# Four of a group's twelve key-stacking transfers issued by ScalarE one unit later

## The chip, the cores and the metric

The kernel runs on the 8 cores of one Trainium2 chip, the same program on each, with no traffic between them. Every core takes one query token in eight. The metric is the device time of one execution in microseconds, set by the slowest core.

In the text PE is the matrix engine (TensorE) and PEld its weight loads, ACT is ScalarE, DVE is VectorE, POOL is GpSimd. SP is the engine (SyncE) that in this kernel issues every DMA transfer; SPq in the rows is its queue.

## The reference

For x of 8 x 1024 x 512 (all products in full accuracy; a layer norm without weights):

```python
n   = layernorm(x)                                   # over the last axis
qkv = einsum('bte,fe->btf', n, in_proj_weight)       # 16 heads of 32
s   = where(causal, q @ k.T / sqrt(32), -inf)        # per head
x   = x + (softmax(s) @ v) @ out_proj_weight.T
n2  = layernorm(x)
for each t of the leading axis (8):                  # a recurrence over x's first axis
    f, i = sigmoid(n2[t] @ wf.T + c @ uf.T + bf), sigmoid(n2[t] @ wi.T + c @ ui.T + bi)
    c    = f * c + i * tanh(n2[t] @ wc.T + c @ uc.T + bc)
out = x + tanh(n2 @ wo.T + c_final @ uo.T + bo)
```

## The kernel before

Every float32 operand is split into two float16 parts, a high one and a low one (what the high one leaves), and a product is three matmuls: high by high, high by low, low by high.

Attention is the long middle stage, from about 90 to 665 us of the span. It runs over 32 **groups** n: 8 batches b with four groups of four heads each (g = 0 to 3). A group is eight **units** u, one per tile of 128 keys. In unit u of group n the kernel makes the scores (PE L905, L907), their exponentials on ACT in two forms (L1099 writes the high part, L1102 a float32 copy), their low part on POOL (L1273), and the product with the values three units later (PE L923). In the same eight units it prepares what comes next:

- the keys of group n + 2. PE projects them in two halves (units 0 to 2); ACT copies the high part out of PSUM into the tile `kstage` (L1065, one copy a half, units 0 and 2); DVE makes the low part beside it (L1426, units 1 and 3) and counts it in `k_done`;
- the **stack** of those keys: for each of the four heads the rows of `kstage` (32 high, 32 low) are moved to other partitions of the tile `ks`, as high, high, low on 96 partitions, so that one matmul does all three passes. These are 12 DMA transfers of 64 KB each (L638), all issued by SP right after the second low half (unit 3). Each adds 16 to `k_stacked`;
- the maxima of group n + 1 (PE L869 and L874, DVE L1445, units 1 to 5): the first one, in unit 1, waits until the stack of n + 1, issued in the group before, is complete in `k_stacked`. ACT's first `kstage` copy of the keys n + 2, in unit 0, waits for the same (the tile has one buffer). The negated maxima come into the scores as extra rows of the queries: PE turns them (L887), ACT copies them (L1085, the last thing of unit 7), and the scores of the next group's unit 0 (PE L905) wait for that copy;
- the values of the next batch (two projections a group, copied by ACT in units 4 and 6, L1078) and chunks of the normalised input;
- in groups with b > 0 the tail of the batch before: g = 0 and 1 have the heads' normalisation and the output projection, and g = 1 to 2 the second layer norm, a chain DVE (L1494, L1495), POOL (L1280), DVE (L1500), ACT (L1118), DVE (L1474), and in unit 2 of g = 2 the transposes of its result on PE (L802).

After attention comes the recurrence (725 to 835 us), all on PE, ACT and DVE.

The order of each engine's instructions is written out by hand: `timeline()` makes one list of steps, and `run(...)` lets each engine emit its share of each step in that order. All engines run their list in order; semaphores do the rest. SP's list holds, beside the stacks, the loads of the input (L556, L563), of the recurrence's weights (L573) with the stores of their split parts (L661), and the small stores and loads of the tails. `STACK_DMAS` (L67) is the 12 by which the waits on `k_stacked` count.

Of the kernel before, what the change touches and what calls it, by code (L numbers as in the profile page):

```python
# [28 lines left out]
H, D = 16, 32  # L29
# [4 lines left out]
HG = P // D  # L34
NG = H // HG
GROUPS = B * NG
# [21 lines left out]
K_SLOTS = 3  # L58
# [48 lines left out]
def unit_index(n, u):  # L107
    return n * UNITS + u
# [25 lines left out]
def timeline():  # L134
# [3 lines left out]
    def add(*step):  # L138
        steps.append(step)
# [5 lines left out]
    def second_batch(at):  # L145

        for stage, e in SECOND_AT.get(at, ()):
            add(stage, *(1, e)[:1 if e is None else 2])
# [36 lines left out]
    add("weight_split", 2)  # L185
    add("keys_low", 0, 1)
    add("queries", 0)
    add("weight_low", 2)
    add("shift_rows", 2)
    for pair in range(TT // 2):  # L190
# [12 lines left out]
    for t in range(TT):  # L203
        if t:
            add("values_low", 0, t - 1)
        if t == 6:
            add("max_parts", 0)
        second_batch(t - TT)
        for part in range(2):
            add("values_in", 0, t, part)  # L210
        if t == TT - 1:
            add("max_rows", 0)
        if t == 0:
            add("keys_low", 1, 1)
        if t == 3:
            add("weight_low", 3)
        if 2 <= t <= 4:
            add("max_chunk", 0, 2 * (t - 2))
            add("max_chunk", 0, 2 * (t - 2) + 1)
# [4 lines left out]
    for n in range(GROUPS):  # L224
        b, g = divmod(n, NG)
        for u in range(UNITS):
            if u or n + 2 >= GROUPS:
                add("scores", n, u)
            else:

                add("keys", n + 2, *KEYS_AT[0][0])
                add("scores", n, u)
            if u == 6 and n + 1 < GROUPS:
                add("max_parts", n + 1)
            if n == 0:
                second_batch(u)
            for step in later.get(unit_index(n, u), ()):
                add(*step)


            maxima = [("max_chunk", n + 1, k) for k in MAX_AT.get(u, ())] if n + 1 < GROUPS else []
            if (n, u) == (GROUPS - 3, 3):

                add("keys_low", GROUPS - 1, 1)
            for step in maxima[:1]:
                add(*step)
            if n + 2 < GROUPS:
                for half, part in KEYS_AT.get(u, ())[0 if u else 1:]:
                    add("keys", n + 2, half, part)
            if b + 1 < B:  # L250
                for k, part in VALUES_AT.get(u, ()):
                    add("values_in", b + 1, 2 * g + k, part)
                if (g, u) == (0, 7):
                    add("queries", b + 1)
            for step in maxima[1:]:
                add(*step)

            if u in (1, 3) and n + 2 < GROUPS and (n, u) != (GROUPS - 3, 3):
                add("keys_low", n + 2, u // 2)
            if u in (5, 7) and b + 1 < B:  # L260
                add("values_low", b + 1, 2 * g + u // 6)
            if (g, u) == (1, 0) and b + 1 < B:
                add("queries_low", b + 1)
            for stage, at in TAIL.items():
                if b and (g, u) == at:
                    add(stage, b - 1)
            if u >= LAG:
                add("values", n, u - LAG)
            elif n:
                add("values", n - 1, u - LAG + UNITS)  # L270
                if u == LAG - 1:
                    add("heads_copy", n - 1)
            if u == 7 and n + 1 < GROUPS:
                add("max_rows", n + 1)
            if lows:
                add("piece_low", lows.pop(0))
            if tops and u in TOPS_AT and (n, u) not in TOPS_SKIP:
                add("piece_top", tops.pop(0))
                if not tops:
                    add("piece_reduce")  # L280
                    scale_at = unit_index(n, u) + SCALE_LATER
            elif not tops and unit_index(n, u) == scale_at:
                add("piece_scale")
            elif splits and not tops and unit_index(n, u) > scale_at and u in SPLITS_AT:
                add("piece_high", splits[0])
                lows.append(splits.pop(0))
            for step in ENDING.get((GROUPS - n, u), ()):
                add(*step)
# [61 lines left out]
def build(nc, a):  # L350
    with ExitStack() as ctx:
# [5 lines left out]
        def sem(name):  # L357
            return ctx.enter_context(nc.semaphore(name))
# [67 lines left out]
        ks_v = ks[:, :].rearrange("p (s h t) -> p s h t", s=K_SLOTS, h=HG)  # L426
        v_v = v[:, :].rearrange("p (s t h d) -> p s t h d", s=2, t=TT, h=H)
        pt_v = pt[:, :].rearrange("p (t l h q) -> p t l h q", t=TT, l=HL, h=HG)
        kstage_v = kstage[:, :].rearrange("p (l t) -> p l t", l=HL)
# [45 lines left out]
        first_normed, first_high, first_low, first_turned = sem("first_normed"), sem("first_high"), slots("first_low"), slots("first_turned")  # L475
# [6 lines left out]
        w_in_place, w_high, w_done = sem("w_in_place"), sem("w_high"), sem("w_done")  # L482
        work_ready = sem("work_ready")
        k_high, k_done, k_stacked = sem("k_high"), sem("k_done"), sem("k_stacked")
# [3 lines left out]
        scores_ready, exp_done, p_done, values_done = sem("scores_ready"), sem("exp_done"), sem("p_done"), sem("values_done")  # L488
# [18 lines left out]
        def work(use):  # L507
            return ps[:, bank_of(use), :]
# [22 lines left out]
        def run(stages):  # L531
            for stage, *at in TIMELINE:
                if stage in stages:
                    stages[stage](*at)
# [9 lines left out]
        def _(sp):  # L544
# [81 lines left out]
            def keys_low(n, half):  # L626
                if half == 0:
                    return

                sp.wait_ge(k_done, 2 * n + 2)  # L630
                if n >= K_SLOTS:
                    sp.wait_ge(scores_ready, unit_index(n - K_SLOTS + 1, 0))
                elif n == K_SLOTS - 1:

                    sp.wait_ge(w_done, 3)
                for h in range(HG):
                    for r, l in enumerate((0, 0, 1)):
                        sp.dma_start(ks_v[r * D:(r + 1) * D, n % K_SLOTS, h], kstage_v[h * D:(h + 1) * D, l]  # L638
                                     ).then_inc(k_stacked, 16)

# [367 lines left out]
        def _(act):  # L1008
# [59 lines left out]
            def values_in(b, t, part):  # L1068
# [6 lines left out]
                if b == 1 and t == 0:  # L1075
# [2 lines left out]
                nc.scalar.activation(v_v[:, b % 2, t, :, 0:D], work(use).rearrange("p (h d) -> p h d", h=H), ACT.Copy  # L1078
                                     ).then_inc(v_high, 1)

            def max_rows(n):
                b, g = divmod(n, NG)
                use = USE["max_rows", n]
                filled(use)
                nc.scalar.activation(qs[3 * D:P, b % 2, g], work(use)[3 * D:P, :].rearrange("p (h q) -> p h q", h=HG),  # L1085
                                     ACT.Copy).then_inc(max_in, 1)
# [84 lines left out]
            def output(b):  # L1171
                act.wait_ge(pre_done, b + 1)
                if b >= 2:
                    act.wait_ge(out_done[b % 2], b // 2)
                nc.scalar.activation(h_out[:, b % 2], pre[:, b % 2], ACT.Tanh).then_inc(h_done, 1)  # L1175

            run({"masks": masks, "first_high": first_high_, "first_copy": first_copy,
                 "weight_split": weight_split, "chunk_high": chunk_high, "queries": queries, "keys": keys,
                 "values_in": values_in, "max_rows": max_rows, "scores": scores, "heads_copy": heads_copy,
                 "heads_high": heads_high, "ln2_high": ln2_high, "heads_turn": heads_turn, "ln2_turn": ln2_turn,  # L1180
# [469 lines left out]
```

## Time and profile before

| | |
|---|---|
| median of 3 runs | 861.42 us (856.43 to 869.96) |
| the profiled execution | 857.06 us |
| its span, the slowest cores (2 and 7) | 855.3 us |
| spans of the other cores | 842.6 to 853.3 us |
| granted TensorE clock, the cores | 0.956 to 0.969 of full speed |

The profile shows one execution on its slowest core (core 7). All times in rows are microseconds from the start of its span unless ns is written; 1.8 us lie around the span. A timeline row gives start, duration, engine, line, operation, output and input, and how many like it were merged; in brackets stands the idle time of the engine ahead of it and what ended that.

### The profile page before, as it was taken

The numbers are of one execution on the slowest core, as the hardware profiler recorded it, in microseconds if no ns is written. First come the engines' busy times: TensorE is split into PE (matmuls) and PEld (weight loads), VectorE is DVE, ScalarE is ACT, GpSimd is POOL, SyncE is SP. The second block draws the span as 40 slices with busy tenths as digits, with TensorE's granted clock in tenths as the row PEclk, the third lists the DMA queues.
The fourth block names the chain that finished last, engine by engine and source line by source line (L and its number), as shares of the span: only waits on it lengthen the run. The fifth ranks groups of instructions, "written<-read, shape, count | busy, mean of one in ns | idle before, by whom it ended". The sixth has DMA issues, their size and how long they took to land.

```text
span 855.3 us, 21210 instructions; the slowest of 8 cores (842.6 to 855.3 us)
## 1 busy us (share of the span) xinstructions
PE 746.3 (87%) x8343; PEld 479.3 (56%) x8343; DVE 535.6 (63%) x1229; ACT 467.0 (55%) x941; POOL 379.2 (44%) x369
## 2 busy tenths in 40 slices
PE   1579788899899889979898998999798899999992
PEld 1234445465555446545554554565454478999991
DVE  6775956876775878578569758656445414444447
ACT  3352645665765656667657757676565553223223
POOL 3464635855773755465456737743233320000002
PEclk9679999999999999999999999999899999999997
DMA  8618284556556545656655575544835600300002
GB/s 265 203 44 205 76 189 142 173 159 197 157 175 193 148 151 163 187 155 202 177 162 170 155 191 144 161 135 119 279 100 153 217 2 23 116 2 2 2 3 99
DMA packets 74659, 119.73 MB, mean 140 GB/s; under 512 B 26176, under 2 KB 37440, under 8 KB 72512
## 3 DMA queue, kind: packets, MB, share of 16 engines
q1 hardware_dynamic: 74560, 118.37, 47.4%
q8 instruction: 67, 1.10, 0.5%
q14 instruction: 32, 0.26, 0.1%
HBM read 75.28 MB, written 14.74 MB: 105 GB/s over the span
## 4 chain that ended last, share of the span: by engine, by line
PE 43%; DVE 14%; SPq 14%; DMA 9%; POOL 8%; issue 7%; ACT 5%; ACTq 0%; DVEq 0%; POOLq 0%
PE ps L791 34%; SPq L638 11%; DMA piece<-in_w_ff 3%; POOL xn L1266 3%; PE ps L923 3%; POOL pt L1273 2%; DMA ks<-kstage 2%; PE ps L869 2%; PE ps L905 2%; DVE xt L1407 1%; DMA xt<-in_x_t 1%; DVE stats L1321 1%; DVE unmaxed L1445 1%; DMA xs<-in_x_nat 1%; POOL token_moments L1246 1%
## 5 line engine op out<-in xcount | busy, mean ns | idle before, releaser
L1273 POOL TENSOR_TENSOR pt<-p,pt 128x512 f16<-128x512 f32 (+7 forms) x256 | 203.6, 802 | 255.9 <-ACT p L1102 255.3
L791 PE MATMUL ps<-xn,w_in 128*128 128x512 f16 (+1 forms) x1152 | 217.4, 335 | 7.6 <-DVE xn L1352 5.4
L1445 DVE CUSTOM_DVE_ANT_0 unmaxed<-ps,mask_q 128x512 bf16<-128x512 f32 x192 | 130.6, 687 | 136.6 <-PE ps L869 90.3
L791 PE MATMUL ps<-w_in,xn 128*128 128x512 f16 x768 | 191.3, 389 | 0.9 <-DVE xn L1416 0.9
L1099 ACT ACTIVATE pt<-ps,exp_scale 128x512 f16<-128x512 f32 (+7 forms) x256 | 128.6, 502 | 97.3 <-PE ps L907 97.2
L791 PEld LDWEIGHTS ps<-xn,w_in 128*128 128x128 f16 x1152 | 94.9, 99 | 83.0 <-issue 11.0
L1102 ACT ACTIVATE p<-ps,exp_scale 128x512 f32<-128x512 f32 (+7 forms) x256 | 128.9, 504 | 10.9 <-POOL pt L1273 10.8
L923 PEld LDWEIGHTS ps<-v,pt 128*128 128x128 f16 x2048 | 94.9, 98 | 49.6 <-issue 5.0
L791 PEld LDWEIGHTS ps<-w_in,xn 128*128 128x128 f16 x768 | 69.5, 99 | 85.4 <-issue 21.4
L923 PE MATMUL ps<-v,pt 128*128 128x65 f16 x2048 | 105.3, 194 | 1.5 <-POOL pt L1273 0.7
L905 PE MATMUL ps<-qs,ks 128*128 128x128 f16 (+7 forms) x1024 | 78.5, 196 | 10.1 <-ACT qs L1085 9.2
L1159 ACT ACTIVATE xs<-ps,gate_bias,gate_scale 128x128 f32<-128x128 f32 x96 | 37.2, 457 | 81.0 <-PE ps L791 81.0
L791 PE MATMUL ps<-kstage,w_in 128*128 128x128 f16 x1152 | 69.4, 221 | 0.0
L791 PE MATMUL ps<-v,xn 128*128 128x128 f16 x1152 | 68.4, 219 | 0.0
L869 PE MATMUL ps<-ks,qs 96*128 96x512 f16 x128 | 49.6, 391 | 21.2 <-DMA ks<-kstage 19.9
L905 PEld LDWEIGHTS ps<-qs,ks 128*128 128x128 f16 x1024 | 52.4, 98 | 25.5 <-ACT qs L1085 20.3
L791 PEld LDWEIGHTS ps<-kstage,w_in 128*128 128x128 f16 x1152 | 66.6, 99 | 0.2
L1078 ACT ACTIVATE v<-ps 128x512 f16<-128x512 f32 x64 | 39.3, 613 | 50.1 <-PE ps L791 50.0
L791 PEld LDWEIGHTS ps<-v,xn 128*128 128x128 f16 x1152 | 65.4, 98 | 0.2
L1256 POOL TENSOR_TENSOR xt<-xt,moments 128x1024 f32<-128x1024 f32 x25 | 58.8, 2352 | 13.5 <-DMA moments<-moments_dram 9.7
L1065 ACT ACTIVATE kstage<-ps 128x512 f16<-128x512 f32 x64 | 38.2, 599 | 46.9 <-DMA ks<-kstage 24.5
L1288 POOL TENSOR_TENSOR pt<-pt,xt 128x512 f32<-128x512 f32 x4 | 6.0, 1499 | 129.3 <-ACT xt L1175 129.3
(140 smaller groups left out, 956.9 us busy)
## 6 DMA issues: line engine op xcount, KB each, us to landing
ks<-kstage SPq DMA_DIRECT2D x384, 64.0 KB, 2.0
piece<-in_w_ff SPq DMA_DIRECT2D x64, 256.0 KB, 4.4
xt<-in_x_t SPq DMA_DIRECT2D x26, 512.0 KB, 5.0
xs<-in_x_nat SPq DMA_DIRECT2D x24, 512.0 KB, 5.7
ff_dram<-piece_parts SPq DMA_DIRECT2D x32, 256.0 KB, 3.1
moments<-moments_dram SPq DMA_DIRECT2D x7, 1024.0 KB, 7.3
pt<-in_x_nat SPq DMA_DIRECT2D x8, 512.0 KB, 8.2
xn<-ff_dram SPq DMA_DIRECT2D x4, 1024.0 KB, 10.2
```

The costliest lines, as they stand in the source:

```text
L638: sp.dma_start(ks_v[r * D:(r + 1) * D, n % K_SLOTS, h], kstage_v[h * D:(h + 1) * D, l]).then_inc(k_stacked, 16)
L791: last = nc.tensor.matmul(out, lhs(x, e), rhs(y, e), start=start and e == 0 and k == 0, stop=stop and e == EC - 1 and k == len(PASSES) - 1 ...
L869: nc.tensor.matmul(ps[:, MAXB + count % 2, :], qs[0:3 * D, b % 2, g, h, :], ks_v[0:3 * D, n % K_SLOTS, h, 0:HALF], start=True, stop=True). ...
L905: nc.tensor.matmul(bank[:, h, 0:NQ - u * OWN], ks_v[:, n % K_SLOTS, h, u * P:(u + 1) * P], qs[:, b % 2, g, h, u * OWN:NQ], start=h == 0, s ...
L923: last = nc.tensor.matmul(bank[:, h], pt_v[:, u, l, h, :], v_v[:, b % 2, u, g * HG + h, :], start=(u, h, l) == (0, 0, 0), stop=(u, h, l) = ...
L1065: nc.scalar.activation(kstage_v[:, 0, half * HALF:(half + 1) * HALF], work(use), ACT.Copy).then_inc(k_high, 1)
L1078: nc.scalar.activation(v_v[:, b % 2, t, :, 0:D], work(use).rearrange("p (h d) -> p h d", h=H), ACT.Copy).then_inc(v_high, 1)
L1099: nc.scalar.activation(pt_v[:, u, 0, :, u * OWN:NQ], bank, ACT.Exp, scale=exp_scale[:, 0:1])
L1102: nc.scalar.activation(p32[:, count % 2, :, 0:columns], bank, ACT.Exp, scale=exp_scale[:, 0:1]).then_inc(exp_done, 1)
L1256: nc.gpsimd.tensor_tensor(chunk_at(b, e), chunk_at(b, e), moments_v[:, 0], ALU.subtract).then_inc(centered, 1)
L1273: nc.gpsimd.tensor_tensor(pt_v[:, u, 1, :, u * OWN:NQ], p32[:, count % 2, :, 0:NQ - u * OWN], pt_v[:, u, 0, :, u * OWN:NQ], ALU.subtract). ...
L1445: nc.vector.tensor_tensor_reduce(unmaxed[:, count % 2], ps[:, MAXB + count % 2, :], mask_q[:, half * HALF:(half + 1) * HALF], 1.0, MASKED, ...
```

## The change

Of the 12 transfers of a stack, SP issues the eight that carry the high part (rows r = 0 and 1), where it issued all twelve. The four that carry the low part (r = 2) are issued from ACT's queue in a new step `keys_stack`, with the same waits that SP has. In the loop the step stands at unit 4, behind the values' copy (one unit after SP's part); for groups 0 and 1 it stands in the part ahead of the loop. The counts in `k_stacked` stay as they were.

```diff
@@ timeline(), ahead of the loop
     add("keys_low", 0, 1)
     add("queries", 0)
+    add("keys_stack", 0)
     add("weight_low", 2)
...
         if t == 0:
             add("keys_low", 1, 1)
+        if t == 1:
+            add("keys_stack", 1)
...
@@ timeline(), in the loop
             if u in (1, 3) and n + 2 < GROUPS and (n, u) != (GROUPS - 3, 3):
                 add("keys_low", n + 2, u // 2)
+            if u == 4 and n + 2 < GROUPS:
+                add("keys_stack", n + 2)
             if u in (5, 7) and b + 1 < B:
                 add("values_low", b + 1, 2 * g + u // 6)
...
@@ SP
                 for h in range(HG):
-                    for r, l in enumerate((0, 0, 1)):
+                    for r, l in enumerate((0, 0)):
                         sp.dma_start(ks_v[r * D:(r + 1) * D, n % K_SLOTS, h], kstage_v[h * D:(h + 1) * D, l]
                                      ).then_inc(k_stacked, 16)
...
@@ ACT
+            def keys_stack(n):
+
+                act.wait_ge(k_done, 2 * n + 2)
+                if n >= K_SLOTS:
+                    act.wait_ge(scores_ready, unit_index(n - K_SLOTS + 1, 0))
+                elif n == K_SLOTS - 1:
+                    act.wait_ge(w_done, 3)
+                for h in range(HG):
+                    nc.scalar.dma_start(ks_v[2 * D:3 * D, n % K_SLOTS, h], kstage_v[h * D:(h + 1) * D, 1]
+                                        ).then_inc(k_stacked, 16)
...
-            run({"masks": masks, "first_high": first_high_, "first_copy": first_copy,
+            run({"masks": masks, "keys_stack": keys_stack, "first_high": first_high_, "first_copy": first_copy,
```

## Rows read from the trace of the kernel before

**Rows 1.** The page, busy time and share of the span: PE.

```profile
PE 746.3 (87%) x8343; PEld 479.3 (56%) x8343; DVE 535.6 (63%) x1229; ACT 467.0 (55%) x941; POOL 379.2 (44%) x369
```

**Rows 2.** Who waited for whom, whole span: us in total, times, longest.

```profile
ACT kstage L1065 <- DMA ks<-kstage: 24.5, 12, 5.2
...
PE ps L869 <- DMA ks<-kstage: 19.9, 11, 4.7
...
PE ps L802 <- DVE parts L1474: 9.5, 5, 2.6
...
PE ps L905 <- ACT qs L1085: 9.2, 16, 1.3
```

**Rows 3.** The page, chain that ended last, shares of the span by line.

```profile
PE ps L791 34%; SPq L638 11%; DMA piece<-in_w_ff 3%; POOL xn L1266 3%; PE ps L923 3%; POOL pt L1273 2%; DMA ks<-kstage 2%; PE ps L869 2%; PE ps L905 2%; DVE xt L1407 1%; DMA xt<-in_x_t 1%; DVE stats L1321 1%; DVE unmaxed L1445 1%; DMA xs<-in_x_nat 1%; POOL token_moments L1246 1%
```

**Rows 4.** Timeline of SP's queue: issues around two stacks, and the last stack.

```profile
531.18 0.33 SPq L563 DMA_DIRECT2D xt<-in_x_t  x1
...
532.08 7.95 SPq L638 DMA_DIRECT2D ks<-kstage  x12
540.08 0.56 SPq L563 DMA_DIRECT2D xt<-in_x_t  x1
...
547.88 8.35 SPq L638 DMA_DIRECT2D ks<-kstage  x12
...
655.93 7.32 SPq L638 DMA_DIRECT2D ks<-kstage  x12
```

**Rows 5.** The stack's line L638: issue durations (min/median/max ns), landing.

```profile
L638 SPq DMA_DIRECT2D ks<-kstage x384: 507/575/1674, 47.2 to 662.7; - x192
...
DMA to landing us min/median/max: 1.9/2.0/12.0
```

**Rows 6.** Timeline of PE: first maximum (L869) of a group waiting for the stack.

```profile
212.17 0.39 PE L869 MATMUL ps<-ks,qs 96*128 96x512 f16 x1 [1.57 <-DMA ks<-kstage]
...
286.86 0.39 PE L869 MATMUL ps<-ks,qs 96*128 96x512 f16 x1 [0.70 <-DMA ks<-kstage]
...
369.02 0.61 PE L869 MATMUL ps<-ks,qs 96*128 96x512 f16 x1 [3.23 <-DMA ks<-kstage]
...
425.52 0.39 PE L869 MATMUL ps<-ks,qs 96*128 96x512 f16 x1 [2.44 <-DMA ks<-kstage]
...
524.40 0.39 PE L869 MATMUL ps<-ks,qs 96*128 96x512 f16 x1 [2.51 <-DMA ks<-kstage]
...
617.37 0.61 PE L869 MATMUL ps<-ks,qs 96*128 96x512 f16 x1 [4.74 <-DMA ks<-kstage]
```

**Rows 7.** Timeline of PE: transposes (L802) of the second layer norm, g = 2.

```profile
216.96 0.61 PE L802 MATMUL ps<-ident,parts 128*128 128x128 f16 x8 [1.14 <-DVE parts L1474]
...
292.51 0.61 PE L802 MATMUL ps<-ident,parts 128*128 128x128 f16 x8 [2.00 <-DVE parts L1474]
...
452.42 0.61 PE L802 MATMUL ps<-ident,parts 128*128 128x128 f16 x8 [2.50 <-DVE parts L1474]
```

**Rows 8.** Timeline of ACT, units 4 to 7 of the group at 541 us.

```profile
549.86 0.61 ACT L1078 ACTIVATE v<-ps 128x512 f16<-128x512 f32 x1 [0.37 <-PE ps L791]
550.46 0.42 ACT L1099 ACTIVATE pt<-ps,exp_scale 128x192 f16<-128x192 f32 x1
550.78 0.41 ACT L1102 ACTIVATE p<-ps,exp_scale 128x192 f32<-128x192 f32 x1
552.58 0.37 ACT L1099 ACTIVATE pt<-ps,exp_scale 128x128 f16<-128x128 f32 x1 [1.38 <-PE ps L907]
...
553.87 0.61 ACT L1078 ACTIVATE v<-ps 128x512 f16<-128x512 f32 x1 [0.66 <-PE ps L791]
...
555.52 0.59 ACT L1085 ACTIVATE qs<-ps 32x512 f16<-32x512 f32 x1
```

**Rows 9.** Timeline of PE there: scores of unit 7, then of the next group.

```profile
553.92 0.25 PE L905 MATMUL ps<-qs,ks 128*128 128x16 f16 x4
...
556.16 0.40 PE L905 MATMUL ps<-qs,ks 128*128 128x128 f16 x4 [0.18 <-ACT qs L1085]
```

**Rows 10.** Timeline of ACT ahead of the loop.

```profile
56.08 1.09 ACT L1065 ACTIVATE kstage<-ps 128x512 f16<-128x512 f32 x2 [3.83 <-DMA ks<-kstage]
```

## The prediction

> **What bounds the kernel now.** I read the page's busy shares first: PE is busy 87% of the span, and no other engine over 63% [rows 1]. So a microsecond is won only where PE waits, and the list of who waited for whom says for what. One PE wait belongs to this change: the first maximum of a group (L869) waits for the stacked keys, 11 times, 19.9 us in all [rows 2]. The next two PE waits of the list will matter as well: the transposes of the second layer norm wait for DVE, 9.5 us, and the scores of a new group wait for ACT's copy of the maxima (L1085), 9.2 us in 16 places [rows 2]. ACT's key copy waits for the same stacks, 24.5 us [rows 2].
>
> The chain that ended last gives SP's issues of L638 11% of the span [rows 3], some 94 us. That is not a gain to be had: it is the length of 11 stacks on the chain, and PE works beside nearly all of it. What can come back is the PE idle time, at most 19.9 us, or 2.3%.
>
> Why a stack is late is seen in SP's queue: twelve issues, one behind the other, take 7.3 to 8.4 us [rows 4], and a group lasts some 16 us (the two stacks of one stretch begin 15.8 us apart [rows 4]). An issue has a median of 0.575 us [rows 5]; the stack of 7.32 us gives 0.61 from one to the next, and in the longer ones single issues take up to 1.67 [rows 4, 5]. A transfer lands 2.0 us after its issue [rows 5]. Where SP begins a stack on time, it just meets the next group's unit 1; where SP comes late from other work, PE waits.
>
> **What the change does, part by part.**
>
> *SP's queue.* It loses four issues a group, 4 x 0.61 = 2.45 us. All that is queued behind a stack moves up by that (input chunks L563, pieces L573 and their stores L661); I price this at nothing, since PE's waits don't name them, and POOL and DVE, who use them, have idle time.
>
> *When a stack is complete.* SP's eight end 2.45 us sooner. ACT's four must not be later. In the group at 541 us SP begins at 547.88 [rows 4]; eight issues with the same long one end near 553.8. ACT is at the new step when the values' copy of 549.86 has started, or at the latest when it has ended at 550.47 [rows 8]; four issues end between 552.3 and 552.9. The low half was ready at 547.88, when SP began, so ACT finds its wait on `k_done` fulfilled. In the groups where SP is late, ACT is the earlier one by more. So a stack is complete 2.45 us sooner in all groups.
>
> *What PE gets of it.* Six of the eleven waits are shown [rows 6]; none of the other five is over 2.44. Four of the eleven lie in groups with g = 2: 1.57, 0.70, 3.23 and 2.51 [rows 6], 8.0 us. In these the transposes of the second layer norm come one unit later, and they wait for a chain through DVE, POOL and ACT that doesn't know of the stack. The pairs tell: 1.57 + 1.14, 0.70 + 2.00, 3.23 + nothing, 2.51 + nothing, and in the g = 2 group at 452 us, which had no wait for the stack, nothing + 2.50 [rows 6, 7]. The sum is 2.5 to 3.2 every time. So take the first wait away there, and L802 waits 2.50 in its place: 11.15 before, 4 x 2.50 = 10.0 after, a gain of 1.15.
> The other seven make 19.9 - 8.0 = 11.9 us. The longest, 4.74, keeps 4.74 - 2.45 = 2.3; the others go wholly. That is a gain of 9.6. In none of these groups does a row show another wait close behind, so I count it in full. Together 10.75 us.
>
> *What ACT pays.* This is the open term, since no row shows a DMA issue on ACT. Behind the new step on ACT stand the exponentials of units 5 to 7, the second values' copy and, last, the copy of the maxima (L1085), for which PE waits already by 0.18 in such groups [rows 9]. Until then ACT itself waits 1.38 and 0.66 us for PE [rows 8], 2.04 in all; I find that sum in 15 of the 30 groups of the loop, and 2.3 to 4.1 in the others. The nearest row for an issue is SP's, 0.61 apiece.
> Below: the issues begin when the copy ahead of them has started, at 549.88. They end at 552.35, and the exponential of 550.46 begins 1.9 late. 1.9 is less than 2.04, so L1085 stands where it was, and the cost is nothing. The unit's second exponential ends at 551.19 + 1.9 = 553.1, ahead of the scores of unit 7 (553.92 [rows 9]) that need it.
> Above: they begin when the copy has ended. Then everything is 2.5 late, 0.46 to 0.49 reach L1085 and PE in 15 groups, and with a little in two more it is 7.8 us. I take the lower value, since SP's rows show an issue following what releases it at once, and the issue doesn't need the copy's result; the upper bound stays in the range.
> The cover ends at (2.04 + 0.6) / 4 = 0.66 us an issue. With 0.8 the same replay of the 30 groups costs 10.5 us, the whole gain; with 1.23, double SP's interval, it costs 53.
>
> *Ahead of the loop.* `keys_stack` for group 0 comes behind the copy of the queries; behind it on ACT are the mask copies and the key copy of 56.08, which waited 3.83 us for this very stack [rows 10]. The masks get 2.5 later inside that wait, the stack ends a little sooner; the weights that follow wait for DVE. Nothing. For group 1 the step falls between two values' copies that wait for PE. Nothing.
>
> *Sum.* 857.06 - 10.75 + 0 = 846.3 us for the profiled execution. It lies 4.36 us below the median of the runs (861.42); with that put back, 850.7, so **851 us**.
>
> **The rivals.**
>
> *A. The two queues hold each other up (slower).* For it: an input load of L563 takes SP 0.33 us alone, but 0.56 when it stands right behind a stack [rows 4]. So something behind SP's sequencer is still at work on the transfer before, and consecutive issues are paced by it. If ACT's issues go through the same thing, then while SP still has some five of its eight to go, each of ACT's four takes two turns, 1.23 us. The copy of the maxima gets 2.36 later in the 15 tight groups and 0.3 to 2.4 in the others, 53 us in the replay; the stretched groups swallow most of the stack waits, some 10 us. 857 + 43 = 900, on the runs' scale 905 us. It decides from 0.8 us an issue on. Against it: 0.23 us may belong to SP's own queue, and a load of another kind was measured.
> The Trainium skill (Perfetto Trace Analysis, section DMA Instruction — HWDGE (DVE, Sync)) says that the descriptor generator is shared by the sequencers that issue such transfers, that each locks it, and that the wait for the lock is within the issue's profiled duration. By that rule the time would be this rival's; no run here has had two issuers.
>
> *B. ACT pays about what PE gains (no change).* Issues that begin only after the copy, or cost 0.7 to 0.8: 8 to 10 us against 10.75, so 858 to 862. The bracket above makes this possible with little missing.
>
> *C. Another wait takes the seven places too (no change).* In the g = 2 groups I see that happen; if heads or maxima do the same elsewhere, only 1 to 3 us remain: 858 to 860. Against it: rows there show no wait close behind.
>
> *D. More than the sum (faster by over 2%).* All 19.9 us of stack waits come back and SP's earlier loads take off more; the layer norm's chain would have to move up with PE. 844 or less.
>
> **How the numbers follow.** Forecast (gain of 5 to 14, 847 to 857) 0.50; B and C together 0.18; A 0.25, which with a partly shared resource spreads over 879 to 915; D 0.07. The forecast's own range is 846 to 857. The 8-in-10 range runs from 844 (most of D left out) up to 900 (the upper half of A left out). 2%, about what a measurement of this kernel can tell from no change, is 17 us: under 844 is faster, over 879 slower. So faster 0.07, same 0.68, slower 0.25.
>
> **What the profile after would show.** Right: SP's stacks of eight of some 5 us; ACT's four issues at 0.55 to 0.65 us each within the time of the values' copy and behind it; the waits of L869 for the stack fall from 19.9 to under 5 us; L802 rises by some 5; L905 behind L1085 stays near 9. Wrong: issues of 0.8 us or more on either queue while both issue, ACT's copy of the maxima late in most groups and the wait of L905 in the tens of us (A); stack waits that stay because ACT's four land last (C). If the issue blocks ACT for longer than its own row shows, the gap ahead of the exponential of unit 5 tells it.

## The result, and the profile after

| | before | after |
|---|---|---|
| median | 860.53 us (856.43 to 869.96, 4 runs) | 849.2 us (846.71 to 850.4, 4 runs) |
| profiled execution, and its slowest core's span | 857.06, 855.3 us | 850.06, 848.3 us |
| spans of all cores | 842.6 to 855.3 us | 830.9 to 848.3 us |
| granted clock of the cores | 0.956 to 0.969 | 0.960 to 0.975 |

The ratio is 0.9864 [0.9821, 0.9906]: 1.4% less, within the 2% that the prediction called "same", and 1.8 us from the 851 forecast. On another chip, that of three of the experiments, the changed kernel gave 0.984 [0.9764, 0.9916].

The page after: busy times, and the chain that ended last by line. Lines have moved: L869 is now L874, L874 is L879, L802 is L807, L905 is L910, L1085 is L1101, L1102 is L1118; SP's stack is L643 and ACT's part L1094.

```profile
PE 743.2 (88%) x8343; PEld 476.5 (56%) x8343; DVE 525.0 (62%) x1229; ACT 460.4 (54%) x941; POOL 388.0 (46%) x369
...
PE ps L796 38%; POOL pt L1289 4%; DMA xt<-in_x_t 4%; ACTq L1094 4%; POOL xn L1282 3%; PE ps L928 3%; POOL xt L1272 3%; PE ps L910 2%; SPq L643 2%; ACT p L1118 2%; PE ps L874 2%; DMA ks<-kstage 2%; DVE stats L1337 1%; DMA piece<-in_w_ff 1%; PE ps L879 1%
```

PE's busy time is hardly less than in [rows 1]; the stack on SP has gone from 11% of the chain [rows 3] to 2%, with 4% for ACT's part. What PE waited for in the whole span, on the slowest core after (us in total, times, longest; one line of 19.8 us, ahead of the loop, stands above these and stood in the list before with 19.4):

```profile
PE ps L807 <- DVE parts L1490: 12.5, 7, 2.5
PE ps L910 <- ACT qs L1101: 11.4, 18, 1.7
PE ps L874 <- DMA ks<-kstage: 10.6, 4, 6.9
...
PE ps L910 <- ACT p L1118: 3.8, 5, 1.9
...
PE ps L879 <- DVE mx L1461: 2.9, 4, 1.7
```

Against [rows 2] the stack's 19.9 us in 11 places are 10.6 in 4, one of them 6.9 long; the transposes' wait has grown from 9.5 to 12.5; a wait for ACT's exponentials (L1118) has grown from 0.4 to 3.8. The list before also had a wait that neither [rows 2] nor the prediction takes up, the maxima's (L874) for DVE, which now stands at 2.9:

```profile
PE ps L874 <- DVE mx L1445: 8.2, 6, 3.5
```

The cores of an execution differ, so the comparisons below use the mean over the eight cores of each core's list of PE's waits, 90 to 700 us, in one profiled execution, and, in the column ahead of the ratio, VectorE's own waits for loads that SP issues. Kernels are ordered by how long SP is held per group; the experiments are explained below. Times are us a core. In the profiled executions of "before", "after" and "behind" all cores were granted 0.956 or more; in the others three (eight on ACT), four (four ahead), two (eight ahead) and all eight (sixteen ahead) were granted less than 0.95, and there PE waits less (last section), so these rows are somewhat too low.

| kernel | stack | parts (L807) | maxima (DVE) | queries (ACT) | exponentials (ACT) | DVE for loads | ratio to before |
|---|---|---|---|---|---|---|---|
| eight on ACT, four on SP | 1.3 | 3.5 | 2.4 | 7.8 | 61.1 | 0.2 | 1.0729 |
| after | 8.1 | 12.4 | 3.2 | 10.4 | 3.4 | 11.8 | 0.9864 |
| after, four spare issues ahead of the eight | 9.7 | 8.2 | 4.2 | 9.1 | 2.8 | 14.0 | 0.9845 |
| after, four spare issues behind the eight | 6.1 | 12.1 | 6.5 | 11.8 | 3.6 | 15.8 | 0.9853 |
| after, eight spare issues ahead | 18.7 | 5.4 | 6.5 | 7.5 | 3.1 | 18.2 | 1.0008 |
| before | 18.4 | 7.2 | 7.5 | 9.0 | 0.4 | 20.0 | 1 |
| after, sixteen spare issues ahead | 55.0 | 0.3 | 6.5 | 4.3 | 1.4 | 23.8 | 1.0841 |

All PE waits together are 53.0 us before and 47.3 after: -10.2 for the stack, +5.2 for the parts, +1.4 for the queries, +3.0 for the exponentials, -4.3 for the maxima, -1.9 for their turning (`mparts`), +1.1 for the rest.

Cores ran at different granted clocks, also within one execution, so beside the ratios I also give the mean span of those cores, over all timed executions, that were granted 0.95 to 0.985. The kernel before gives 848.1, 849.5 and 848.7 on the three chips used for the experiments (94, 34 and 82 cores), the changed one 838.4 (26) on the second of them. In the runs of the result it is 840.7 (32), so a difference of 2 us between kernels on different chips says nothing. I call this mean the time at like clock.

### The profile page after: what moved, and what is told of

Read it like the earlier page. It is cut to its first block, busy times and chain, and to the rows that moved or that the text cites. A ratio compares the mean times of both kernels' runs of the same rounds, so it can differ in the third digit from the quotient of the medians.

```text
span 848.3 us, 21240 instructions; the slowest of 8 cores (830.9 to 848.3 us)
## 1 busy us (share of the span) xinstructions
PE 743.2 (88%) x8343; PEld 476.5 (56%) x8343; DVE 525.0 (62%) x1229; ACT 460.4 (54%) x941; POOL 388.0 (46%) x369
## 4 chain that ended last, share of the span: by engine, by line
PE 48%; DVE 11%; POOL 11%; DMA 8%; ACT 7%; issue 7%; SPq 5%; ACTq 4%; DVEq 0%; POOLq 0%
PE ps L796 38%; POOL pt L1289 4%; DMA xt<-in_x_t 4%; ACTq L1094 4%; POOL xn L1282 3%; PE ps L928 3%; POOL xt L1272 3%; PE ps L910 2%; SPq L643 2%; ACT p L1118 2%; PE ps L874 2%; DMA ks<-kstage 2%; DVE stats L1337 1%; DMA piece<-in_w_ff 1%; PE ps L879 1%
## 5 line engine op out<-in xcount | busy, mean ns | idle before, releaser
L1289 POOL TENSOR_TENSOR pt<-p,pt 128x512 f16<-128x512 f32 (+7 forms) x256 | 214.0, 846 | 249.0 <-ACT p L1118 248.9
L796 PE MATMUL ps<-w_in,xn 128*128 128x512 f16 x768 | 189.1, 385 | 0.9 <-DVE xn L1432 0.9
L796 PEld LDWEIGHTS ps<-xn,w_in 128*128 128x128 f16 x1152 | 95.0, 100 | 84.3 <-issue 10.4
L1118 ACT ACTIVATE p<-ps,exp_scale 128x512 f32<-128x512 f32 (+7 forms) x256 | 128.7, 503 | 11.8 <-POOL pt L1289 11.8
L796 PEld LDWEIGHTS ps<-w_in,xn 128*128 128x128 f16 x768 | 69.0, 98 | 84.3 <-issue 17.9
L910 PE MATMUL ps<-qs,ks 128*128 128x128 f16 (+7 forms) x1024 | 78.8, 197 | 15.9 <-ACT qs L1101 11.4
L910 PEld LDWEIGHTS ps<-qs,ks 128*128 128x128 f16 x1024 | 52.1, 98 | 33.8 <-ACT qs L1101 24.9
L1272 POOL TENSOR_TENSOR xt<-xt,moments 128x1024 f32<-128x1024 f32 x25 | 58.7, 2349 | 18.7 <-DMA xt<-in_x_t 10.7
L874 PE MATMUL ps<-ks,qs 96*128 96x512 f16 x128 | 49.1, 387 | 11.1 <-DMA ks<-kstage 10.6
L1282 POOL TENSOR_TENSOR xn<-xt,xn 128x1024 f16<-128x1024 f32 x25 | 55.8, 2233 | 2.2 <-ACT xn L1054 2.2
```

Source lines behind the costliest of these rows:

```text
L796: last = nc.tensor.matmul(out, lhs(x, e), rhs(y, e), start=start and e == 0 and k == 0, stop=stop and e == EC - 1 and k == len(PASSES) - 1 ...
L874: nc.tensor.matmul(ps[:, MAXB + count % 2, :], qs[0:3 * D, b % 2, g, h, :], ks_v[0:3 * D, n % K_SLOTS, h, 0:HALF], start=True, stop=True). ...
L910: nc.tensor.matmul(bank[:, h, 0:NQ - u * OWN], ks_v[:, n % K_SLOTS, h, u * P:(u + 1) * P], qs[:, b % 2, g, h, u * OWN:NQ], start=h == 0, s ...
L1118: nc.scalar.activation(p32[:, count % 2, :, 0:columns], bank, ACT.Exp, scale=exp_scale[:, 0:1]).then_inc(exp_done, 1)
L1272: nc.gpsimd.tensor_tensor(chunk_at(b, e), chunk_at(b, e), moments_v[:, 0], ALU.subtract).then_inc(centered, 1)
L1282: nc.gpsimd.tensor_tensor(xn_v[:, b % 2, 1, e], chunk_at(b, e), xn_v[:, b % 2, 0, e], ALU.subtract).then_inc(xn_done, 1)
```

## The experiments

The theory: PE is released by the landing of the stack's last transfer, SP's line of issues made that late, and ACT has some 2.6 us of cover in unit 4. Rivals: it is the number of queues that counts; it is SP's time behind the stack that counts; ACT pays as much as PE gains.

**Without the low transfers.** The changed kernel, four low transfers left out of every group from the fourth on, and the counts that the waits on `k_stacked` use lowered with them.

```diff
-                for h in range(HG):
+                for h in range(HG if n < K_SLOTS else 0):
                     nc.scalar.dma_start(ks_v[2 * D:3 * D, ...
```

> This kernel leaves out the four low-part transfers of every stack from group 3 on (its output is therefore not the reference's): SP issues its eight, ACT issues none. It prices what ACT pays in the changed kernel (849 us). If the issues on ACT lie in its idle time, as forecast, only the few microseconds that show in the changed kernel's waits can come back (the scores waiting for ACT's exponentials and maxima copy: 15.2 us on the slowest core against 11.5 on the same core before): 844 to 848 us. If ACT pays about what PE gains (rival B), 8 to 10 us come back: 839 to 841 us. If the queues hold each other up, SP's eight issues get shorter than in the changed kernel, median 0.575 instead of 0.592 us.

858.04 us, 0.9891 [0.9859, 0.9922]; at like clock 838.4 (18), 0 to 2 us below the changed kernel. The 1 to 5 us that were expected did not come back in the ratio. The waits show why, if cores of like clock are compared. On the two profiled cores that were granted 0.962 and 0.965, the exponentials cost 0.4 (3.4 in the changed kernel) and the queries 7.6 (10.4), but the parts' wait is 17.0, where the changed kernel has 12.4:

```profile
PE ps L811 <- DVE parts L1496: 17.0, 7, 2.9
```

On four cores granted 0.926 to 0.938 it is 12.8, against 9.5 in the changed kernel at 0.932 to 0.935. What ACT gives back, the transposes' wait takes. So next to nothing that can be measured was left to win by sparing ACT. SP's issues have a median of 575 ns on the slowest core here and 592 on that of the changed kernel, as the expectation's last sentence has it for queues that hold each other up; but these are different cores. On one and the same core (core 2) it is 591 here, 592 in the changed kernel, and 591 before the change.

**ACT's issues without a gain.** The kernel before, with four spare stores of 6 KB from ACT at unit 4.

```diff
+            if u == 4 and n + 2 < GROUPS:
+                add("keys_stack", n + 2)
...
+                for h in range(HG):
+                    nc.scalar.dma_start(spare_dram[n, h], bias...).then_inc(spare_stored, 16)
```

> The kernel before, SP with all twelve, and ACT issues four small spare stores (6 KB each) a group at the place of the new step. It is the price of four issues on ACT alone. If they lie in ACT's idle time: 859 to 863 us, the scores' waits for ACT up by no more than 4 us. If two issuing queues hold each other up (rival A): stacks on SP longer than 8.3 us, 870 us or more. If issues on ACT cost about 0.3 us a group beyond the cover (rival B): 867 to 870 us.

866.8 us, 1.0031 [1.0000, 1.0061], or 851.3 against 848.1 at like clock: ACT's four issues cost 0 to 5 us, with a stack wait of 16.7. SP's stacks of twelve are not longer for it (median over all cores 8.07 us, before 8.03), where rival A wanted more than 8.3. ACT's issues had a median of 468 ns, shorter than the stack's 613, so this is a lower bound for it.

**SP held with stores of 6 KB behind the eight.**

```diff
                         sp.dma_start(ks_v[r * D:(r + 1) * D, ...
+                for h in range(HG):
+                    sp.dma_start(spare_dram[n, h], bias...).then_inc(spare_stored, 16)
```

> The changed kernel, but SP issues four small spare stores (6 KB each, of a tile that nobody changes, to memory that nobody reads) behind its eight, so its queue is as long as in the kernel before while stacks are complete as early as in the changed one. If the gain comes from sooner complete stacks, 849 to 852 us and stack waits of PE near 10 us. If it comes from SP's other transfers going out sooner, 858 to 861 us.

874.53 us, 1.0071 [1.0028, 1.0114]: the gain is gone, and the time is over both expected ranges, though the stack's wait stays at 9.1 us. All its profiled cores were granted 0.925 to 0.936; against the changed kernel's four at 0.932 to 0.935 the mean span is 10.4 us longer and PE's waits are 7.6 longer, 6.0 of them for the maxima. That spoke for the rival of SP's time, and led to the next three, with stores of 4 bytes, so that hardly any bytes come with the issues.

**Four spare stores behind the eight, and four or eight or sixteen ahead of them.** The changed kernel with

```diff
+                for h in range(HG):          # 8 or 16 for the larger doses; behind the loop in one run
+                    sp.dma_start(spare_dram[n, h, 0:1, 0:1], bias[0:1, 0, 0:1]).then_inc(spare_stored, 16)
                 for h in range(HG):
                     for r, l in enumerate((0, 0)):
```

> The changed kernel with the same four spare stores of 4 bytes behind the eight: SP is held as long as before, but the eight land as in the changed kernel. Theory (the stack's landing counts): waits for the stack stay at 5 to 11 us and the ratio at 0.985 to 0.990. Rival (SP's queue behind the stack counts: the earlier run with spare stores of 6 KB each in this place gave 1.007): ratio 1.000 or more, with PE or VectorE waiting longer for what SP loads behind the stack. If this run stays near 0.987 and that one did not, it is the bytes of the 6 KB stores that cost, not SP's time.

> The changed kernel with four spare stores of 4 bytes on SP ahead of each group's eight transfers: twelve issues again, the eight land about 2 us (4 x 0.5) later, hardly any bytes more. Theory (what PE waited for is the landing of the stack, and that is set by the issues ahead of it): the first product's wait for the stack returns to 15 to 20 us, the transposes' wait for the parts falls back to 5 to 9, and the ratio is 1.000 to 1.006 (the gain is gone, ScalarE's part of the price stays). Rival (PE gains because whatever SP issues behind the stack starts sooner): the same ratio as with the four stores behind the eight. Rival (PE gains because ScalarE's four transfers are those that end last, or because two rings carry them): SP's eight still land sooner than twelve, the ratio stays near 0.987.

SP's queue with four ahead (start, duration, line, count):

```profile
547.92 1.13 SPq L646 DMA_DIRECT2D spare_dram<-bias  x4
549.09 5.05 SPq L649 DMA_DIRECT2D ks<-kstage  x8
```

A store of 4 bytes takes less than I had counted, and the cores differ: four hold SP for 1.2 us on the even cores and 1.5 on the odd ones, behind the eight for 1.4 and 1.7 (medians), where 2.0 were expected. Behind the eight: 851.99 us, 0.9853 [0.9772, 0.9935], 839.7 at like clock. Ahead: 851.92 us, 0.9845 [0.9721, 0.9970], 839.1. Neither lost more than 1.4 us beside the changed kernel's 838.4, so with 1.2 to 1.5 us ahead the expected return of the stack's wait failed to come; equal ratios for both places are what the rival of SP's time had forecast. Either two queues were the point, or the places hid the first microsecond, since they wait 1.9 us for the parts anyway. The larger doses tell these two apart.

> The changed kernel with eight spare stores of 4 bytes on SP ahead of each group's eight transfers. Four of them took 1.13 us, so eight take 2.3: the eight transfers land about as late as twelve did before the change. Theory (the stack's landing, not the number of queues, made the gain; with four stores it was not felt, because the places wait 1.9 us for the keys' parts anyway): the wait for the stack goes from 8 us (mean over the cores, changed kernel) to 15 to 19, that for the parts from 12 to 6 to 8, and the ratio to 0.995 to 1.005. Rival (two queues carry the stack side by side, and the four low transfers were the ones that ended last): waits as in the changed kernel, ratio 0.984 to 0.990.

> The same with sixteen spare stores, 4.6 us. Theory: the eight land 2.2 us later than the stack did before the change; nothing hides that any more, so each place pays it in full: the wait for the stack 40 to 70 us, ratio 1.03 to 1.06. Rival (two queues side by side): half of the delay is still hidden, the wait for the stack under 25 us and the ratio under 1.01.

With eight, the spare stores hold SP for 2.5 us on the even cores and 3.2 on the odd ones, and the kernel is where it was before the change: 864.97 us, 1.0008 [0.9956, 1.0059], 848.7 against 848.7 at like clock. Its waits on one core (L881, L886 and L814 are the changed kernel's L874, L879 and L807):

```profile
PE ps L881 <- DMA ks<-kstage: 20.9, 11, 5.7
...
PE ps L886 <- DVE mx L1468: 8.1, 6, 2.8
...
PE ps L814 <- DVE parts L1497: 4.3, 3, 2.0
```

Eleven waits for the stack, as in [rows 2], with two queues still in use. So the queues' number made no gain: what counts is how long SP is held. With sixteen (5.3 us a group on the even cores, 6.4 on the odd ones): 935.15 us, 1.0841 [1.0788, 1.0894], a stack wait of 55 us where theory said 40 to 70, and a ratio above its 1.03 to 1.06. On the even cores, from 0 over 1.2 and 2.5 to 5.3 us of delay, the time at like clock goes 837.3, 838.3, 845.5, 893.3 (the last from six cores): flat as long as the parts' wait covers it, then steeper as more groups come to wait. The odd cores go 839.4, 839.8, 852.0 for 0, 1.5 and 3.2; at sixteen none of them was granted 0.95. There, between 0.92 and 0.95, nine even cores take 898 us and twelve odd ones 931: 1.1 us more in 30 groups is 33, the whole difference. (With four ahead stack and parts together are 17.9 us, after the change 20.5: one wait has only taken the other's place.)

These doses stand ahead of the eight, so they delay the stack and, by the same time, all that SP issues behind it. A hold of 2.5 us behind the eight, by stores of 4 bytes, wasn't run; the 6 KB stores held SP for 2.1 us there, and their bytes came with it. So it is shown that SP's shorter hold made the gain, but not how much of it came by the earlier stack and how much by the earlier loads.

The run with eight keeps ACT's four issues and holds SP about as long as before; it prices ACT's part anew, at 0.1% [-0.4, 0.6], 1 us.

**ACT's step two units later.** Unit 6 for unit 4.

```diff
-            if u == 4 and n + 2 < GROUPS:
+            if u == 6 and n + 2 < GROUPS:
```

> The changed kernel with the step two units later, behind the second values' copy. There ACT has next to no idle time left ahead of the copy of the maxima. If four issues hold ACT's queue for their 2.5 to 2.7 us and are free only for the idle time behind them, the copy of the maxima comes some 2 us late in nearly every group: 885 to 905 us, with the scores' waits for ACT up by 30 us or more. If issues don't hold ACT up at all, only the later stacks count (complete some 0.5 us behind the first maximum in most groups): 855 to 866 us, and the new waits stand at the stack (L874).

910.02 us, 1.0506 [1.0421, 1.0591], at or just over the upper end of the theory's range. The mean wait for the queries has grown fivefold, from 10.4 to 52.2 us, and the stack's is 9.8; on one core:

```profile
PE ps L910 <- ACT qs L1101: 46.6, 26, 3.4
```

**Eight transfers on ACT, four on SP.**

```diff
-                    for r, l in enumerate((0, 0)):
+                    for r, l in enumerate((0,)):
...
+                    for r, l in ((1, 0), (2, 1)):
                         nc.scalar.dma_start(ks_v[r * D:(r + 1) * D, ...
```

> The changed kernel with eight of a group's twelve transfers on ScalarE in place of four, and four on SP. ScalarE's turn of issuing then lasts 8 x 0.61 = 4.9 us where the prediction put the end of its cover at four of 0.66 us. Theory (ScalarE has 2.6 us of cover in this unit): 2.2 us per group come through in most of the 30 groups, the wait for the queries 40 to 65 us, ratio 1.03 to 1.06. Rival (ScalarE's issuing runs beside its own copies and exponentials and costs it nothing): the wait for the queries stays near 10 us, the ratio at or under 0.987.

928.98 us, 1.0729 [1.0656, 1.0801]. ACT's timeline in one group, and PE's waits on that core:

```profile
547.15 0.61 ACT L1083 ACTIVATE v<-ps 128x512 f16<-128x512 f32 x1 [0.68 <-PE ps L796]
547.22 5.24 ACTq L1095 DMA_DIRECT2D ks<-kstage  x8
552.56 0.42 ACT L1116 ACTIVATE pt<-ps,exp_scale 128x192 f16<-128x192 f32 x1 [4.80 <-issue]
```

```profile
PE ps L910 <- ACT p L1119: 65.7, 29, 5.1
```

The cover is as the prediction had it, the place is not. 65.7 us in 29 places are 2.3 us each, and eight issues of 0.61 less 2.6 of cover are 2.3; but the wait stands at the scores that need the exponentials of unit 5, and not at the copy of the maxima, where the expectation had it. Nearly all of it comes through, 60 us at like clock (898.1 against 838.4), over the expected range; that the stack's wait fell to 1.3 us gave back little.

**The layer norm's turn moved, alone and with the late weight load.** The step `ln2_turn` is the transposes L807 of the second layer norm's result; the expectations call it the turn "for the next keys" and what it waits for the keys' parts, but these are the parts of that result.

```diff
-        "ln2_turn": (2, 2)}
+        "ln2_turn": (2, 3)}
...
-ENDING = {(6, 0): (("load_ff", 0),), ...
+ENDING = {(6, 5): (("load_ff", 0),), ...
```

> The changed kernel with the first of the two further moves alone: the layer norm's second turn for the next keys at (2, 3) in place of (2, 2). Theory (after the change the wait for the keys' parts stands in the place of the stack's, 12 us a core): that wait falls to 2 to 4 us, the one for the stack stays at 6 to 9, ScalarE takes part of the gain back (queries 13 to 17 us in place of 10), ratio 0.977 to 0.984. Rival (in the run of both moves the weight load brought all of the gain): ratio as the changed kernel's, 0.984 to 0.988.

> The changed kernel with two further moves: the layer norm's second turn for the next keys begins one unit earlier or later in its group's order ((2, 3) for (2, 2)), aimed at the transposes' wait for the keys' parts, and the last weight load's first part is issued in unit 5 of its group in place of unit 0, aimed at the one stack that lands 7 us late behind 4 MB of weights. Theory (after the change the seven places wait for the parts instead, 1.9 us each, and one stack waits 7 us for saturated DMA engines): 10 to 13 us and 4 to 5 us come back, ratio 0.966 to 0.975. Rival (a third wait stands right behind both): 0.980 to 0.987, with another PE wait of 10 us or more.

The turn alone: 845.61 us, 0.9798 [0.9741, 0.9856], 837.5 at like clock, 1 to 3 us below the changed kernel. Both: 850.69 us, 0.9799 [0.9745, 0.9854], on another chip, 831.5 at like clock. One core with the turn alone:

```profile
PE ps L910 <- ACT qs L1101: 13.9, 17, 3.1
PE ps L874 <- DMA ks<-kstage: 5.8, 2, 4.3
PE ps L910 <- ACT p L1118: 5.4, 8, 1.9
...
PE ps L807 <- DVE parts L1490: 2.5, 1, 2.5
```

and with both:

```profile
PE ps L910 <- ACT qs L1101: 18.8, 18, 5.2
...
PE ps L874 <- DMA ks<-kstage: 1.2, 2, 0.7
```

The turn takes 9.9 us off the parts' wait (mean 12.4 to 2.5), and ACT takes 7.4 of them back (queries 10.4 to 15.3, exponentials 3.4 to 5.9). The weight load takes the stack's wait from 8.3 to 1.6, and by like clock 6 us off the time (on two chips); the two ratios don't tell them apart. With both, the run on the changed kernel's chip was 0.9799 against 0.984, intervals overlapping; at like clock 7 us faster. It is the fastest version by that measure, and what stands behind it is ACT, at 23 us (17.1 + 5.9). The rival that a third wait takes over was nearer than the theory.

## Why the prediction was right, and where only its sum was

**When a stack is complete: right.** Two stacks on SP, and ACT's fours of those groups and one more; the first pair overlaps, and in the second ACT has ended when SP begins:

```profile
153.52 5.01 SPq L643 DMA_DIRECT2D ks<-kstage  x8
...
337.22 5.09 SPq L643 DMA_DIRECT2D ks<-kstage  x8
```

```profile
155.56 2.66 ACTq L1094 DMA_DIRECT2D ks<-kstage  x4
...
333.88 3.22 ACTq L1094 DMA_DIRECT2D ks<-kstage  x4
...
408.38 2.44 ACTq L1094 DMA_DIRECT2D ks<-kstage  x4
```

Eight take 5.0 us (forecast "some 5"), a stack of twelve 7.3 to 8.4 [rows 4]. The run with eight stores ahead put 2.5 to 3.2 us back and the gain went.

**Rival A (the queues hold each other up): wrong.** The eight of 153.52 have ACT's four in their midst and take 5.01 us, those of 337.22 come after ACT's and take 5.09. ACT's four take 2.66 inside SP's stack; ahead of SP's they take 2.44 in one group and 3.22 in another. The medians are 592 ns (SP) and 613 ns (ACT) on this core, core 2; the rival needed 0.8 us or more. The 575 of [rows 5] is core 7's, an odd one; core 2 had 591 before the change, so a second issuer adds 1 ns to SP's median (20 to the mean over all cores, 625 to 645). By the Trainium skill (Perfetto Trace Analysis, section DMA Instruction — HWDGE (DVE, Sync)) the wait for the generator's lock would stand in these durations. What they could hold of it is some 0.02 us an issue; the trace shows no exclusive turn of a whole issue.

**What ACT pays: right in its mechanism, a little low in its size.** The group of [rows 8] after the change, ACT and then PE (first the end of the scores of unit 5, which the exponential of 544.61 needs):

```profile
541.74 0.61 ACT L1083 ACTIVATE v<-ps 128x512 f16<-128x512 f32 x1 [0.39 <-PE ps L796]
541.80 2.70 ACTq L1094 DMA_DIRECT2D ks<-kstage  x4
544.61 0.42 ACT L1115 ACTIVATE pt<-ps,exp_scale 128x192 f16<-128x192 f32 x1 [2.25 <-PE ps L912]
...
545.75 0.61 ACT L1083 ACTIVATE v<-ps 128x512 f16<-128x512 f32 x1
...
547.39 0.59 ACT L1101 ACTIVATE qs<-ps 32x512 f16<-32x512 f32 x1
```

```profile
542.11 0.19 PE L912 MATMUL ps<-mask_t,identb 128*128 128x64 bf16 x1
...
548.04 0.40 PE L910 MATMUL ps<-qs,ks 128*128 128x128 f16 x4 [0.18 <-ACT qs L1101]
```

The issues begin 0.06 us after the copy ahead has started, the choice that the prediction made; the gaps of 1.38 and 0.66 are gone; and PE's wait behind the copy of the maxima is 0.18, as in [rows 9]. The trace names PE for the 2.25 us ahead of the exponential, but PE's scores were done at 542.30 and ACT's own issuing lasts to 544.50: it is the issues that fill the gap. In other groups the cover ended a little sooner: 3.0 us for the exponentials and 1.4 for the queries were to be nothing. Three runs price ACT's part at 0 to 2, 1 and 3 us; the upper bound was 7.8.

**The g = 2 places: right.** L802 was to take over with 2.50 each and rise by 5. It took over with 1.6 to 2.0 in most places and rose by 5.2 (mean over the cores); without ACT's issues (core 6 of that run) it takes 2.5 to 2.9. The second row is such a place; the first and third belong to the next point:

```profile
130.47 0.39 PE L874 MATMUL ps<-ks,qs 96*128 96x512 f16 x1 [2.16 <-DMA ks<-kstage]
...
213.54 0.61 PE L807 MATMUL ps<-ident,parts 128*128 128x128 f16 x8 [1.97 <-DVE parts L1490]
...
611.43 0.61 PE L874 MATMUL ps<-ks,qs 96*128 96x512 f16 x1 [6.95 <-DMA ks<-kstage]
```

**The seven other places: mis-sized.** The stack's waits were to fall under 5 us and stayed at 8.1, because the longest, 4.74 [rows 6], became not 2.3 but 6.95 on this core (last row above), and one of the first batch, 0.7 before on this core, became 2.16 (first row). SP's queue and the DMA engines ahead of the long one show why (the second fence gives, for 590 to 610 us, the busy time of PE, PEld, DVE, ACT and POOL, then the granted clock, the DMA engines' busy share and GB/s):

```profile
590.73 0.63 SPq L691 DMA_DIRECT2D w_in<-ff_dram  x1
591.41 6.18 SPq L666 DMA_DIRECT2D ff_dram<-piece_parts  x1
...
600.37 5.82 SPq L643 DMA_DIRECT2D ks<-kstage  x8
```

```profile
590.00:610.00 20.00, 14.31 (x152) 8.14 (x150) 7.43 (x20) 10.03 (x22) 6.18 (x8) 0.94 1.01 295
```

Four weight loads of 1 MB each stand ahead, the DMA engines are busy throughout (share 1.01), and a single issue takes 6.18 us. SP's eight are through at 606.19, and PE gets the stack at 611.43. That stack waits for transfers, not for issues. With the loads moved, the stack's wait went from 8.3 to 1.6 (mean).

**SP's queue behind the stack: the term that was wrong.** I priced it at nothing, "since PE's waits don't name them, and POOL and DVE, who use them, have idle time". PE's list did have 8.2 us for DVE's maxima, the next PE line below those of [rows 2]. One place shows how it hangs on SP. Before the change, SP, DVE and PE (L1321 reads the loaded input, L874 needs the maxima behind it on DVE):

```profile
101.24 8.65 SPq L638 DMA_DIRECT2D ks<-kstage  x12
...
110.54 0.46 SPq L556 DMA_DIRECT2D xs<-in_x_nat  x1
...
117.81 1.29 DVE L1321 BATCH_NORM_STATS2 stats<-xs 128x6 f32<-128x512 f32 x2 [7.86 <-DMA xs<-in_x_nat]
...
119.75 0.64 PE L874 MATMUL ps<-ks,qs 96*64 96x512 f16 x2 [3.48 <-DVE mx L1445]
```

After, on core 2, where PE has no such wait any more (before the change the same core's waits were 6.97 for DVE and 2.58 for PE):

```profile
101.46 5.09 SPq L643 DMA_DIRECT2D ks<-kstage  x8
...
107.22 0.45 SPq L561 DMA_DIRECT2D xs<-in_x_nat  x1
...
113.01 1.29 DVE L1337 BATCH_NORM_STATS2 stats<-xs 128x6 f32<-128x512 f32 x2 [2.85 <-DMA xs<-in_x_nat]
```

And with the 6 KB stores behind the eight, on core 7 again (L886 is L874 of the kernel before):

```profile
100.89 5.36 SPq L645 DMA_DIRECT2D ks<-kstage  x8
...
109.42 0.43 SPq L563 DMA_DIRECT2D xs<-in_x_nat  x1
...
118.48 1.29 DVE L1344 BATCH_NORM_STATS2 stats<-xs 128x6 f32<-128x512 f32 x2 [8.88 <-DMA xs<-in_x_nat]
...
120.42 0.64 PE L886 MATMUL ps<-ks,qs 96*64 96x512 f16 x2 [4.50 <-DVE mx L1468]
```

DVE stands in order: what waits behind the late statistics are the maxima, and PE needs their buffers. PE's list names DVE, and the cause is SP's queue two steps back. The table's column of DVE's waits rises with every hold of SP, from 0.2 to 23.8 us, and PE's wait for the maxima goes with it from 2.4 to between 6.5 and 7.5 (7.9 with the 6 KB stores, where DVE waits 22.8). So up to 4.3 us of PE's waits came back by this way, against nothing in the sum; it is also the main wait that the 6 KB stores brought back. What it is worth in time is open. With 4-byte stores behind the eight the maxima's wait is back at 6.5 and hardly any time is lost (839.7 against 838.4), since the stack's wait and the turning's are 2.1 and 0.9 shorter there. And in the place shown the 6 KB stores let the load out 1.1 us earlier than before the change, and yet DVE gets it 0.7 later: that speaks for a share of their bytes in their 12.7 us (851.1 against 838.4 at like clock), and how much wasn't separated.

**The sum.** 10.75 was forecast, for one core. The waits, as means of the cores, account for 5.7: 10.2 of the stack (17.6 in the prediction's sum), 5.2 given to the parts (6.9), 4.4 to ACT (nothing), 6.2 won with the maxima and their turning (nothing), 1.1 given elsewhere. The medians of the runs differ by 11.3, the means of the cores' spans in the two profiled executions by 8.9 (849.7 and 840.7). Of these 8.9, 5.7 are the waits, and PE's busy time fell by 3.6 (744.5 to 740.9), with a mean granted clock of 0.965 for 0.961; together they are a little more than the difference. That the median came within 1.8 us of 851 is thus in part luck: the terms erred both ways, too much from the stack, nothing from DVE's chain, and a part of the difference is the clock's. Also, the 16 us that the prediction gives a group are those of one pair of stacks; attention's 575 us in 32 groups are 18. No term hangs on it.

## What to carry to other kernels

Move issues off a queue when its transfers end a wait, and count what each wait falls back on: here another wait of 1.9 us stood behind the one removed, so that a first microsecond of delay could be added back at hardly any cost. Follow what stands behind the moved issues through each in-order engine that uses it; PE's list of waits names only the last link. Compare issue times on the same core, and waits at like clock. Before giving issues to a computing engine, add up its idle time up to the next instruction that somebody waits for: four issues fitted here, and eight, or four two units later, cost 50 to 60 us at like clock.

## What was unexpected in the hardware

Issues of ACT begin while its previous instruction still runs (0.06 us after a copy of 0.61 us has started), and hold back the activations behind them.

Two engines issuing at once hardly slow each other: eight on SP take 5.01 us with the other's four in their midst and 5.09 without.

Even and odd cores issue at different speeds. Stores of 4 bytes have a median of 252 ns on the even cores and 343 on the odd ones in all four runs that have them (here sixteen ahead, core 0 and core 1), while the stack's 64 KB take 591 on the even cores and 575 on the odd ones before the change:

```profile
L646 SPq DMA_DIRECT2D spare_dram<-bias x512: 214/253/512, 45.9 to 702.3; - x171
```

```profile
L646 SPq DMA_DIRECT2D spare_dram<-bias x512: 214/344/645, 46.7 to 736.3; - x171
```

Nor is an issue of fixed length on one core: on the changed kernel's slowest core 512 to 2,131 ns for the stack's 64 KB, and 6.18 us for one store behind 4 MB of loads.

In one execution of the changed kernel cores 0 to 3 were granted 0.967 to 0.975 and cores 4 to 7 0.932 to 0.935 of the full clock:

```profile
core 3: 840.1 us, clock 0.967
core 5: 852.7 us, clock 0.933
```

At the lower clock PE waits less (35.6 us against 47.8, means of four cores) and still ends later. Lists of waits are therefore best compared between cores of like clock.
